# Global attention on one core: first scores spread over all ten rounds and begun in the group before

**Profile.** One profiled execution on the slowest core, in us unless ns is written; L12 is line 12 of the kernel. 1 busy time (PEld: TensorE's weight loads), 2 busy tenths in 40 slices (PEclk: granted clock), 3 DMA queues, 4 the chain that ended last, 5 costly groups with the idle time before them and its releaser, 6 DMA issues. The chain is left out here.

```text
span 5872.2 us, 149075 instructions
## 1 busy us (share of the span) xinstructions
PE 4768.2 (81%) x55030; PEld 3126.4 (53%) x55030; DVE 4184.1 (71%) x5662; ACT 2929.4 (50%) x4796; POOL 2687.4 (46%) x1428
## 2 busy tenths in 40 slices
PE   3754777654888857999999899998999899999995
PEld 2533444431334425666666666666666666666664
DVE  4354111143665658999999889898998898999995
ACT  0001222212554435666666666666666666666663
POOL 0000000011000017777777677776767677777772
PEclk8665889876999978999999999999999999999997
DMA  0000000103111011111211121112111121111111
GB/s 21 0 9 0 28 29 24 32 20 62 22 27 27 12 43 47 36 36 36 62 36 36 36 58 36 35 36 49 49 36 33 41 56 33 34 40 40 37 37 48
DMA packets 154626, 202.75 MB, mean 35 GB/s; under 512 B 42073, under 2 KB 80867, under 8 KB 152815
## 3 DMA queue, kind: packets, MB, share of 16 engines
q1 hardware_dynamic: 154512, 201.17, 14.6%
HBM read 63.67 MB, written 11.53 MB: 13 GB/s over the span
## 5 line engine op out<-in xcount | busy, mean ns | idle before, releaser
L1818 POOL TENSOR_TENSOR d_rnorm<-d_sq_clip,neg_half 128x32 f32<-128x32 f32 x192 | 1048.7, 5462 | 70.9 <-DVE d_sq_clip L1650 70.4
L1808 POOL TENSOR_TENSOR d_qk_swap<-d_qk_raw,d_rot 128x512 f32<-128x512 f32 x768 | 960.7, 1284 | 15.2 <-ACT d_qk_raw L1493 14.1
L1267 PE MATMUL d_pair<-d_wqkv,d_xin 128*128 (+1 forms) x1536 | 756.0, 616 | 91.9 <-DVE d_probs L1671 39.3
L99 POOL TENSOR_TENSOR ln_post_rstd<-ln_post_var,neg_half 128x8 f32<-128x8 f32 x16 | 26.6, 1661 | 1586.4 <-DVE ln_post_var L80 1586.4
L961 DVE TENSOR_REDUCE c_mx<-c_ps 128x1 f32<-128x512 f32 (+3 forms) x768 | 396.9, 554 | 266.7 <-PE c_ps L812 260.5
L1795 POOL TENSOR_TENSOR d_probs<-d_probs,d_prec 128x1024 f32<-128x1024 f32 x192 | 368.9, 1921 | 466.6 <-DVE d_prec L1682 466.6
L1279 PE MATMUL d_pair<-ident,d_qk_part 128*128 128x128 f32 x3072 | 430.4, 279 | 140.7 <-DVE d_qk_part L1661 137.7
L1279 PEld LDWEIGHTS d_pair<-ident,d_qk_part 128*128 128x128 f32 x3072 | 358.4, 143 | 322.2 <-issue 242.8
L1632 DVE TENSOR_TENSOR d_qk_part<-d_qk_raw,d_rot 128x1024 f32<-128x1024 f32 x384 | 471.8, 1229 | 47.2 <-issue 34.3
L939 ACT ACTIVATE c_pt<-c_ps 128x512 f32<-128x512 f32 (+1 forms) x640 | 330.5, 557 | 290.7 <-PE c_ps L827 286.6
L1493 ACT ACTIVATE d_qk_raw<-d_pair 128x512 f32<-128x512 f32 x768 | 424.7, 592 | 96.8 <-PE d_pair L1267 96.5
(11 more groups left out here) (248 smaller groups left out, 9509.0 us busy)
## 6 DMA issues: line engine op xcount, KB each, us to landing
d_band<-d_own_t SPq DMA_DIRECT2D x768, 64.0 KB, 2.0
d_band<-d_prev_t SPq DMA_DIRECT2D x576, 64.0 KB, 2.0
d_v_prev<-d_v SPq DMA_DIRECT2D x192, 128.0 KB, 2.3
b_w<-in_L_ffn_w SPq DMA_DIRECT2D x64, 256.0 KB, 3.4
d_band_prev<-d_prev_t SPq DMA_DIRECT2D x192, 64.0 KB, 2.0
d_wqkv<-in_L_ffn_Wqkv SPq DMA_DIRECT2D x6, 1536.0 KB, 8.9
c_qp<-c_q_scratch SPq DMA_DIRECT2D x96, 64.0 KB
c_kp<-c_k_scratch SPq DMA_DIRECT2D x96, 64.0 KB
```

Of the source, the lines that this page charges most:

```text
L1267: eng.matmul(bank(QK_AT[u][c]), xin[p][:, :], wqkv[:, bass.ds(par, 1), c * 512:(c + 1) * 512].rearrange("p l n -> p (l n)"), start=True, s ...
L1808: mm = eng.tensor_tensor(qk_swap[:, which, :, out:out + hd], qk_raw[:, which, :, src:src + hd], rot[:, bass.ds(par, 1), which, 1, bass.ds( ...
L1818: eng.tensor_tensor(rnorm[:, :], sq_clip[:, :], neg_half[:, 0:2 * HEADS], ALU.pow).then_inc(rn_ready, 1)
```

**Starting point.**

- median of 3 runs: 5879.48 us (5873.65 to 5885.23)
- the profiled execution: 5873.94 us, its span 5872.2 us
- TensorE, busy in the span: 81%
- VectorE: 71%
- ScalarE: 50%
- GpSimd: 46%
- row maxima (L961), first to last: 1382.9 to 2095.2 us of the span

**Task.**

```python
def _L1_attn_ref(x, Wqkv, Wout, alpha, beta):      # x: (4, 1024, 128), 16 heads
    qkv = x @ Wqkv.T
    q, k, v = jnp.split(qkv, 3, axis=-1)
    q, k, v = heads(q), heads(k), heads(v)
    logits = jnp.einsum('bhqd,bhkd->bhqk', q, k) * scale
    logits = logits + _fourier_bias(alpha, beta, t)[None]
    logits = jnp.where(causal[None, None], logits, -jnp.inf)
    attn = jax.nn.softmax(logits, axis=-1)
    out = jnp.einsum('bhqk,bhkd->bhqd', attn, v)
    return out.transpose(0, 2, 1, 3).reshape(b, t, d) @ Wout.T
...
x = x + _layernorm(_L1_attn_ref(_layernorm(x, axis=-1), L1_attn_Wqkv, L1_attn_Wout, L1_attn_alpha, L1_attn_beta), axis=-1)
```

**Modification.** The 48 first scores are spread over all ten rounds, five a round (four in two of them), and the sequence starts in round 7 of the turn before: rounds 7, 8 and 9 of a turn compute first scores 0 to 12 for the group after the next, rounds 0 to 6 first scores 13 to 47 for the next group. The maxima are negated in round 6 and turned by TensorE in round 7; VectorE splits them (`halved`) after the maxima of round 7 and no longer waits for the turning directly after negating. The opening turn computes 48 + 13 first scores, the last turn but one stops after round 6, the last has none as before. The wait for the placed rows of queries and keys moves from the start of a turn to its round 7 and asks for one group more. In a round the four first scores between the second scores stay; of the rest one is left behind the values instead of two, and the turning of the maxima comes before the values.

```diff
@@ -633,10 +633,10 @@
         R = len(ROUNDS)
         HALF = sum(1 for s in ROUNDS if s[0] == 0)
         N1, N2 = GROUP * len(S1), GROUP * R
-        S1_ROUNDS = 8
-        BEHIND = N1 // S1_ROUNDS - GROUP
-        TURN_AT, NEGM_AT = HALF + 2, S1_ROUNDS
-        assert N1 == S1_ROUNDS * (GROUP + BEHIND) and TURN_AT < NEGM_AT < R
+        EARLY = 3
+        EACH = [GROUP + 1 - int(k in (1, 2)) for k in range(R)]
+        TURN_AT, NEGM_AT = HALF + 2, R - EARLY
+        assert sum(EACH) == N1 and TURN_AT < NEGM_AT < R
 
         NG = H // GROUP
         first_in, passed = sem("first_in"), sem("passed")
@@ -658,16 +658,24 @@
 
 
             prepare(0)
-            body(None, 0, -1, True)
+            body(None, 0, -1, 2)
             with eng.Fori(0, BATCH - 1) as b:
                 prepare(b + 1)
                 with eng.Fori(0, NG) as g:
-                    body(g, b, b * NG + g, True)
+                    body(g, b, b * NG + g, 2)
                 finish(b)
-            with eng.Fori(0, NG - 1) as g:
-                body(g, BATCH - 1, (BATCH - 1) * NG + g, True)
-            body(NG - 1, BATCH - 1, BATCH * NG - 1, False)
+            with eng.Fori(0, NG - 2) as g:
+                body(g, BATCH - 1, (BATCH - 1) * NG + g, 2)
+            body(NG - 2, BATCH - 1, BATCH * NG - 2, 1)
+            body(NG - 1, BATCH - 1, BATCH * NG - 1, 0)
             finish(BATCH - 1)
+
+        def first_scores(r, live, maxima):
+            if r >= R or maxima < (2 if r >= NEGM_AT else 1):
+                return []
+            k = (r + EARLY) % R
+            lo = sum(EACH[:k]) if live or r else 0
+            return [(2 if r >= NEGM_AT else 1, c) for c in range(lo, sum(EACH[:k + 1]))]
 
         with nc.Block() as block:
             @block.sync
@@ -797,16 +805,16 @@
 
                 def body(g, b, G, maxima):
                     live = g is not None
-                    if maxima:
-                        eng.wait_ge(placed, (G + 2) * PLACED + 16 * PARTS)
+                    if not live:
+                        eng.wait_ge(placed, PLACED + 16 * PARTS)
                         eng.sem_inc(passed, 1)
 
-                    def first(c):
+                    def first(ahead, c):
                         hh, (qt, k0, nk, diag) = c // len(S1), S1[c % len(S1)]
-                        head = (0 if g is None else ((g + 1) % NG) * GROUP) + hh
+                        head = ((ahead - 1) * GROUP if g is None else ((g + ahead) % NG) * GROUP) + hh
                         bank = S1B[c % 2]
-                        if c >= 2:
-                            eng.wait_ge(mx_done, (G + 1) * N1 + c - 1)
+                        if live or ahead == 2 or c >= 2:
+                            eng.wait_ge(mx_done, (G + ahead) * N1 + c - 1)
                         if diag:
                             eng.matmul(ps[:, bank, nk - P:nk], ident_b[:, :], mask_q[:, :], start=True, stop=False, skip_group_check=True)
                         eng.matmul(ps[:, bank, 0:nk], qp[0:FEAT, bass.ds(head, 1), qt * P:(qt + 1) * P].rearrange("p a q -> p (a q)"),
@@ -861,24 +869,24 @@
                             eng.wait_ge(on_ready, 2 * G + 1)
                         eng.transpose(ps[0:GROUP * TB, MB, 0:P], negm[:, :], ident[:, :]).then_inc(m_turned, 1)
 
-                    c = 0
                     for r in range(R + 1):
+                        todo = first_scores(r, live, maxima)
+                        if maxima == 2 and r == NEGM_AT:
+                            eng.wait_ge(placed, (G + 3) * PLACED + 16 * PARTS)
+                            eng.sem_inc(passed, 1)
                         for hh in range(GROUP):
                             if live and r < R:
                                 second(r, hh)
-                            if maxima and r < S1_ROUNDS:
-                                first(c)
-                                c += 1
+                            for x in todo[hh:hh + 1]:
+                                first(*x)
+                        if maxima and r == NEGM_AT:
+                            turn_maxima()
                         if live and r >= 1:
                             values(r - 1)
                         if live and r == TURN_AT:
                             turn_out(0)
-                        if maxima and r < S1_ROUNDS:
-                            for _ in range(BEHIND):
-                                first(c)
-                                c += 1
-                        if maxima and r == NEGM_AT:
-                            turn_maxima()
+                        for x in todo[GROUP:]:
+                            first(*x)
                     if live:
                         turn_out(1)
 
@@ -955,9 +963,9 @@
                 def body(g, b, G, maxima):
                     live = g is not None
 
-                    def largest(c):
+                    def largest(ahead, c):
                         hh, (qt, k0, nk, diag) = c // len(S1), S1[c % len(S1)]
-                        eng.wait_ge(s1_ready, (G + 1) * N1 + c + 1)
+                        eng.wait_ge(s1_ready, (G + ahead) * N1 + c + 1)
                         eng.tensor_reduce(mx[:, hh, qt, k0 // 512:k0 // 512 + 1], ps[:, S1B[c % 2], 0:nk], AX.X, ALU.max).then_inc(mx_done, 1)
 
                     def read_out(blk):
@@ -978,7 +986,10 @@
                         late = mx[:, :, 4:TB, :]
                         eng.tensor_tensor(late[:, :, :, 0], late[:, :, :, 0], late[:, :, :, 1], ALU.max)
                         eng.drain()
-                        eng.tensor_scalar(negm[:, :].rearrange("p (h t) -> p h t", t=TB), mx[:, :, :, 0], -1.0, None, ALU.mult).then_inc(negm_ready, 1)
+                        eng.tensor_scalar(negm[:, :].rearrange("p (h t) -> p h t", t=TB), mx[:, :, :, 0], -1.0, None, ALU.mult)
+                        eng.drain().then_inc(negm_ready, 1)
+
+                    def halved():
                         eng.wait_ge(m_turned, G + 2)
                         turned_m = ps[0:GROUP * TB, MB, 0:P]
                         if live:
@@ -989,18 +1000,17 @@
                         eng.drain()
                         eng.tensor_copy(mrow[:, 1, :], mrest[:, :]).then_inc(m_ready, 1)
 
-                    c = 0
                     for r in range(R + 1):
-                        if maxima and r < S1_ROUNDS:
-                            for _ in range(GROUP + BEHIND):
-                                largest(c)
-                                c += 1
+                        for x in first_scores(r, live, maxima):
+                            largest(*x)
                         if live and r == HALF:
                             read_out(0)
                         if live and r == TURN_AT:
                             divided(0)
-                        if maxima and r == S1_ROUNDS - 1:
+                        if maxima and r == NEGM_AT - 1:
                             negated()
+                        if maxima and r == NEGM_AT:
+                            halved()
                     if live:
                         read_out(1)
                         divided(1)
```

**Forecast.** No engine was taken as full; VectorE paces the six-score rounds. 3.9 + 0.6 - 1.2 + 1.0 = 4.3 us in 14 turns gives 60 us; with both ends, net 61 us: 5818 us, between 5792 and 5846 us.

**After the run.** The edit hardly moved the run time (-0.44%).

The changed kernel takes 5853.9 us (median of 7 runs, 5849.9 to 5864.0) against 5881.8 us for the kernel before (7 runs, 5873.7 to 5887.5): a ratio of 0.9956, 95% interval 0.9944 to 0.9968. By that ratio it is 26 us faster (28 us between the medians). The forecast was 5818 us. Both kernels once more, in another set of runs: 5829.4 against 5855.8 us, ratio 0.9955 (0.9938 to 0.9972).

A forecast was written before the change was run, and what follows sets the result against it.

The forecast's parts named there:

- the spreading of the scores: Global attention turns: levelling first scores over ten rounds wins 3.9 + 0.6 us and loses 1.2 us a turn.
- The four scores in rounds 8 and 9: End of a turn: four narrow first scores each, mostly hidden by TensorE and ScalarE, add 0.6 us a round.
- Seven maxima less in rounds 0 to 6: First seven rounds of a turn: each loses one row maximum on VectorE, 7 x 0.55 = 3.9 us less.
- The fixed part of a round: Rounds of six scores: value matmuls keep TensorE from feeding VectorE through two banks, an estimated 0.85 us a round.
- The split of the maxima: Turn's end: the split ends rounds earlier and no longer holds back the next exponentials, 1.1 us less, except across a batch.
- The ends of the stage: Last turn but one saves some 7 us; the opening, with 13 more unhidden first scores, costs about 6 us more.
- The other side: Rounds 8 and 9: added scores make VectorE late for the last read-out, cancelling the gain, 5892 us; slower given 0.02.

**Why the prediction was wrong.**

The forecast was 5818 us, 61 us less; the change gave 26 us. The direction was right.

**The main cause of what was measured.** The change takes 1.33 us off a turn of 41.18 us (1.0 us off the shorter turns of the kernel before). All of it is the wait at the turn's end: the row maxima of the next group go through memory, and in the kernel before TensorE stood still for 0.8 to 1.1 us until that transfer had landed. From round 9 to the next turn's exponentials it took 5.04 us with that wait and 3.69 us without it or scores, 1.35 us. A kernel that begins the scores early but leaves them at six a round had a turn of 40.03 us, 1.15 us of the 1.33 us.

**The step that failed** was the spreading of the scores, forecast to save 3.3 us a turn (3.9 + 0.6 won in rounds 0 to 7, 1.2 lost in rounds 8 and 9) and measured at 0.0 us: 2.5 + 0.3 won, 1.4 + 1.4 lost. It was wrong at both ends.

- The four scores in rounds 8 and 9 were called narrow and put at 0.6 us a round, since "TensorE and ScalarE hide most". They are not narrow: they have 128, 512, 256 and 512 columns in round 8 and 384, 512, 512 and 128 in round 9, and their maxima are busy for some 2.1 us a round. And TensorE could hide nothing: its records filled 2.40 of 2.40 us in the empty round 8 of the kernel before. Four scores that nobody reads, put in an empty round of 2.05 us, made it 2.90 us; that is 0.85 us by TensorE alone. The rest of the 1.4 us, 0.5 to 0.6 us, comes with the real scores and their maxima: TensorE's weight loads now wait for VectorE to free a bank, 0.39 us in round 8, where the split of the maxima stands ahead of the next maximum on VectorE, and 0.53 us in round 9 (timeline of PEld in the changed kernel):

```profile
1906.10 0.10 PEld L819 LDWEIGHTS c_ps<-c_mask_q,c_ident_b 128*128 128x128 bf16 x1 [0.39 <-DVE c_mx L969]
...
1909.32 0.10 PEld L819 LDWEIGHTS c_ps<-c_mask_q,c_ident_b 128*128 128x128 bf16 x1 [0.32 <-DVE c_mx L969]
...
1909.91 0.10 PEld L819 LDWEIGHTS c_ps<-c_mask_q,c_ident_b 128*128 128x128 bf16 x1 [0.21 <-DVE c_mx L969]
```

  No run measures this part alone. (The Trainium skill, TensorE: Matmul & The Clock Gate, Step-by-step: what each phase is for, says that matmuls stay in program order and only weight loads are pulled ahead; the traces agree, a second score of the changed kernel starts at 1906.29 us behind the first score that waited until 1906.10 us.) In round 9 their place is part of it: with two of the four behind the last value step the turn fell from 39.85 to 39.00 us.
- Seven maxima less in rounds 0 to 6 were put at 7 x 0.55 = 3.9 us, and the rounds lost 2.51 us. The average was the wrong price: the kernel before kept the last six scores of a group for round 7, and four of these have the full 512 columns (0.69 us each), so what left rounds 0 to 6 in sum was cheaper. By the records the maxima of these rounds fell from 20.87 to 17.89 us, by 3.0 us. Of that again 0.5 us did not shorten the rounds. A maximum's time is not worth its whole length: with maxima 11.3 us shorter in a turn the turn fell by 5.0 us, and VectorE's waiting grew by 6.1 us.
- The fixed part of a round, 0.85 us in which the value matmuls keep VectorE unfed, exists: with exponentials and values in bf16 the value step fell from 1.0 to 0.34 us, VectorE's wait ahead of the maxima from 9.5 to 4.9 us, and the turn to 34.28 us. It was not paid twice more for two more rounds with scores: the wait was 9.0 us with eight such rounds and 9.5 us with ten (both begun early), and 4.9 us in both with bf16. The length of the value step matters for the spreading by another way. With bf16, ten rounds instead of eight gave 1.04 us (35.32 against 34.28 us at the full granted clock) instead of 0.18 us. The likely reason is the first point: an empty round then leaves TensorE some 0.8 us instead of 0.2 us, an estimate from the steps' lengths. It is argued and was not tested alone.

**The split of the maxima**, forecast at 1.1 us a turn, gave 1.35 us by the ledger, and TensorE's wait for it in the kernel before was 0.83 to 1.12 us: a step that held.

**The ends of the stage.** The last turn but one went from 40.7 us to 34.2 us (forecast 7 us less). From the first maximum to the first value rows it takes 53.6 us instead of 47.1 us (forecast 6 us more). Both held, and they nearly cancel. The 14 turns between them became 21.7 us shorter in one pair of traces (629.0 to 607.3 us) and 16.3 us in the other (622.6 to 606.3 us), turns across a batch included, and the stage 21.7 and 17.0 us. The forecast for the stage was 61 us. The whole executions of the two pairs differ by 23.1 and 15.6 us, so the traces leave nothing sure outside the stage; the 26 us that both ratios give lie a little over them, and that rest stays open. The kernel before, run twice, differs by 5.5 us in this stage alone (716.8 and 711.3 us).

**The other side** that was named was VectorE coming late for the last read-out, costing in rounds 8 and 9 what the other rounds gain, for 5892 us. Its balance came true (2.8 us won, 2.8 us lost), but not its mechanism: at the last read-out VectorE stands idle for 1.07 us and waits for the value matmuls. It is TensorE that is held up, its last second scores standing behind first scores that wait for a bank. The exponentials of round 9 stretch from 1.21 us to 1.81 us (1908.56 to 1910.37 us), and the read-out starts 1.39 us after them instead of 0.76 us. The time stayed under the kernel before's because the wait for the maxima went.

A version that beats both: two of round 9's four scores behind the last value step took 5818.3 us against 5855.8 us for the kernel before in the same set (0.9940, 0.9924 to 0.9957), where the changed kernel took 5829.4 us. With bf16 exponentials and values on top 5777.8 us against 5849.3 us (0.9875, 0.9858 to 0.9891), at the price of that rounding.

**What to carry to other kernels.**

Before work is moved from full rounds into empty ones, read every engine in the empty round, above all the one that must issue the work: here ScalarE was full, VectorE was busy for 1.11 of 2.40 us, and TensorE's records already filled 2.40 of 2.40 us. The ledger of a turn needs a line for every round, the ones that get longer too, and each piece of work that is moved needs its own length and not the average: widths of 128 to 512 columns took 0.28 to 0.69 us here. What did pay was to take a chain (reduce, turn, split, two transfers) off the start of the next turn, and that needed only the earlier start.

**What the runs showed of the hardware.**

With bf16 values TensorE's granted clock fell in turns where it had been 1.00 with float32 values. In the kernel before, with bf16 values, four of the six turns in the middle of a batch took 39.9 to 40.3 us, the others 38.1 us; in the kernel with six a round begun early three of six took 36.9 us, the others 35.3 us. The windows at the start of such a turn of the former (start:end in us, length, PE, PEld, DVE, ACT, POOL busy, then the clock):

```profile
1857.00:1859.00 2.00, 1.25 (x17) 0.47 (x15) 0.84 (x4) 1.38 (x5) 0.00 (x0) 1.00 0.04 8
1859.00:1861.00 2.00, 0.66 (x4) 0.42 (x4) 1.02 (x3) 0.47 (x1) 0.00 (x0) 0.96 0.03 8
1861.00:1863.00 2.00, 1.64 (x9) 1.02 (x10) 0.29 (x1) 0.73 (x2) 0.00 (x0) 0.50 0.41 84
...
1869.00:1871.00 2.00, 2.00 (x12) 0.74 (x9) 1.11 (x2) 1.19 (x2) 0.00 (x0) 0.50 0.53 66
1871.00:1873.00 2.00, 1.66 (x15) 1.00 (x11) 1.62 (x4) 0.50 (x2) 0.00 (x0) 0.98 0.32 44
```

TensorE was busy for 1.25 and 0.66 of 2 us at the turn's end, where it waits for the read-out and the maxima; then it ran for some 10 us at 0.50, which is 1.2 GHz, and came back to 2.4 GHz. The kernel before with float32 values has the same wait at a turn's end (1.16 and 0.90 of 2 us from 1884 to 1888 us) and kept 1.00. The kernel with scores over ten rounds and bf16 values was at 1.00 in the middle turns of its batches. TensorE's busy share of a turn does not tell them apart: 32.28 of 38.14 us in a turn of the kernel before with bf16 values, and 35.03 of 41.18 us in the one with float32 values that kept 1.00, are both 85%. What made the clock fall stays open.

A float32 value step of four heads side by side took 1.0 us for 512 columns and, in two halves, 1.36 us with one narrow score between them: each half has 0.64 us on its records against 1.07 us for the whole. Cutting the step to let VectorE in made the turn 1.2 us longer, and VectorE's wait ahead of the maxima 10.7 us instead of 9.5 us.
